# Four graph layers on eight cores: layer 1 mask and exponential sums moved between engines

## The diff under test

For items 0 to 5 the matmul that adds the mask to the score tile goes away, the next one opens the bank (`start`), and VectorE adds the mask to the tile in SBUF after the leaky relu of ScalarE and before the maximum. For items 6 to 8 the exponentials of ScalarE no longer write their sums (`accum_out`); VectorE reduces the tile afterwards, before the reciprocal that needs the sums, and a new semaphore `heads_summed` keeps the tile from being overwritten before. The fillers before the first product read a tile that VectorE zeroes at its first instruction, not the identity that GpSimd builds, and are nine. The costs in the model follow, and the numbers that lean the priorities are new (left out here), so that the orders of all engines are others.

```diff
--- before.py
+++ after.py
@@ -77,6 +77,18 @@
 LATE_STREAMS = 3
+def sums_by_dve(q):
+    return STREAM[q] >= NS
+def mask_by_dve(q):
+    return STREAM[q] < NS
 WIDE = {7: (2, 0), 8: (2, 0)}
@@ -109,10 +121,10 @@
 IDLE_PRODUCT = 213
-IDENT_READY = 1600
...
+FIRST_FILLERS = 9
...
@@ -304,7 +316,7 @@
                 deps += [att("dve", (2, "X", 0), 2)]
-            spent = {"T": cost(0, 218), "P": 748 if layer == 1 else 718, "R": cost(20, 56), "X": 690 if layer == 1 else cost(20, 168),
+            spent = {"T": cost(0, 218), "P": 748 if layer == 1 else 718, "R": cost(20, 56), "X": (430 if mask_by_dve(q) else 650) if layer == 1 else cost(20, 168),
                      "Y": 436 if layer == 1 else cost(0, 109), "O": 750, "A": 218 if layer == 1 else cost(0, 432)}[kind]
@@ -324,12 +336,14 @@
             elif kind == "X" and layer == 1:
-                task("act", part, 478, me("pe"))
-                task("dve", part, 600, me("act"))
+                task("act", part, 478, me("pe"), *([att("dve", (1, "X", u - 2), 2)] if sums_by_dve(q) and u > 1 else []))
+                task("dve", part, 1230 if mask_by_dve(q) else 600, me("act"))
                 drain[b] = me("act")
-                task("act", name(1), 1172 + 4 * 93, me("dve"))
+                task("act", name(1), 1172 if sums_by_dve(q) else 1172 + 4 * 93, me("dve"))
+                if sums_by_dve(q):
+                    task("dve", name(2), 600, me("act", 1))
             elif kind == "X":
-                task("act", part, cost(50, 107), me("pe"))
+                task("act", part, cost(50, 107), me("pe"), *([att("dve", X1, 2)] if sums_by_dve(q) else []))
                 task("dve", part, cost(70, 135), me("act"))
@@ -340,7 +354,8 @@
             elif layer == 1:
-                task("dve", part, 1520 if u < n - 1 else 1900 if n == 1 else 1790, me("pe"), *([of("pool", "more0", q)] if u else [of("act", "apply0", q)]))
+                task("dve", part, 1520 if u < n - 1 else 1900 if n == 1 else 1790, me("pe"), *([of("pool", "more0", q)] if u else [of("act", "apply0", q)]),
+                     *([att("dve", (1, "X", 2 * u + 1), 2, lag=0)] if sums_by_dve(q) else []))
                 drain[b] = of("dve", *part, lag=LAT - 900 if u < n - 1 else LAT - 1175)
@@ -372,7 +387,7 @@
         if not end:
-            n = int((start - IDENT_READY) / (2 * IDLE_PRODUCT))
+            n = FIRST_FILLERS
         if n and (not k or max(done[t] for t, _ in node_taken(k)) + LAT <= end):
@@ -483,6 +498,7 @@
         ident = sb("ident", [P, P])
+        blank = sb("blank", [P, P])
         ident_b = sb("ident_b", [P, P], BF16)
@@ -562,7 +578,7 @@
         raw_pT = {1: as_weights(prob[1][1]), 2: as_weights(result[0]), 3: as_weights(result[1])}
-        ident_ready = sem("ident_ready")
+        ident_ready, blank_ready = sem("ident_ready"), sem("blank_ready")
         dve_wrote, pool_wrote = sem("dve_wrote"), sem("pool_wrote")
@@ -580,6 +596,7 @@
             sems(n, NSTR) for n in ("att_filled", "xT_hi_ready", "parts_ready", "mtop_ready", "summed", "prob_ready"))
+        heads_summed = {s: sem(f"heads_summed_{s}") for s in range(NS, NSTR)}
         exp_ready, less_ready, y0_ready, added, normed, stored = (
@@ -841,8 +858,8 @@
                 else:
-                    pe.wait_ge(ident_ready, 1)
-                eye = ident_b if k else ident
+                    pe.wait_ge(blank_ready, 1)
+                eye = ident_b if k else blank
                 for _ in range(n):
@@ -971,10 +988,11 @@
                     row = rows[s][:, k, :]
-                    pe.matmul(bank[:], ident_b[:], neg1[p][:, g0 + k, :].unsqueeze(1).to_broadcast([P, HU, P]),
-                              start=True, stop=False, skip_group_check=True)
+                    if not mask_by_dve(q):
+                        pe.matmul(bank[:], ident_b[:], neg1[p][:, g0 + k, :].unsqueeze(1).to_broadcast([P, HU, P]),
+                                  start=True, stop=False, skip_group_check=True)
                     pe.matmul(bank[:], row, sel16[:, HU * half:HU * (half + 1), :].rearrange("r a b -> r (a b)"),
-                              start=False, stop=False, skip_group_check=True)
+                              start=mask_by_dve(q), stop=False, skip_group_check=True)
                     for h in range(HU):
@@ -1096,6 +1114,10 @@
                 if kind == "X" and phase == 0:
+                    if sums_by_dve(q) and layer == 1 and u > 1:
+                        act.wait_ge(heads_summed[s], u - 1)
+                    if sums_by_dve(q) and layer > 1:
+                        act.wait_ge(heads_summed[s], 2 * n)
                     w = HU if layer == 1 else n
@@ -1104,6 +1126,9 @@
                         e = prob[s][u % 2][:, h, :]
+                        if sums_by_dve(q):
+                            last = act.activation(e, e, ACT.Exp, bias=mtop[s][u % 2][:, h:h + 1])
+                            continue
                         last = act.activation(e, e, ACT.Exp, bias=mtop[s][u % 2][:, h:h + 1],
@@ -1154,6 +1179,7 @@
             def consts():
+                dve.memset(blank[:], 0.0).then_inc(blank_ready, 1)
                 dve.wait_ge(ident_ready, 1)
@@ -1314,8 +1340,17 @@
                     dve.wait_ge(*taken)
+                    if layer == 1 and mask_by_dve(q):
+                        e = prob[s][u % 2][:, 0:w, :]
+                        mask = neg1[ITEMS[q][0]][:, ITEMS[q][1] + u // 2, :]
+                        settle(dve.tensor_tensor(e, e, mask.unsqueeze(1).to_broadcast([P, HU, P]), ALU.add))
                     dve.tensor_reduce(mtop[s][u % 2][:, 0:w], prob[s][u % 2][:, 0:w, :], AX.X, ALU.max, negate=True).then_inc(mtop_ready[s], 1)
-                if kind == "X" and phase == 2:
+                if kind == "X" and phase == 2 and layer == 1:
+                    dve.wait_ge(prob_ready[s], nth(q, u, graphs=2, each=1))
+                    dve.tensor_reduce(zsum1[s][:, u // 2, HU * (u % 2):HU * (u % 2 + 1)], prob[s][u % 2][:, 0:HU, :],
+                                      AX.X, ALU.add).then_inc(heads_summed[s], 1)
+                elif kind == "X" and phase == 2:
                     dve.wait_ge(summed[s], nth(q, layer - 2, each=2))
@@ -1327,6 +1362,8 @@
                 if kind == "A" and layer == 1:
+                    if sums_by_dve(q):
+                        dve.wait_ge(heads_summed[s], 2 * u + 2)
                     settle(dve.reciprocal(rz[s][:], zsum1[s][:, u, :]))
```

More of the change, by code:

```diff
@@ L111 @@
 IDLE_PRODUCT = 213
-IDENT_READY = 1600
-LEAN = [[1513265, 4656678, 173881], [16253, -13034, 2244641], [-1367378, 2152529, 2588646], [-1797917, 882177, 36488], [607023, -1428411, -2147343], [629068, -2124745, 1911906], [3590359, 1646090, -778489], [-673060, 2050164, 367366], [-669447, 1013920, 369190]]
-PAIR_LEAN = [1245610, -3436, 1408674, -2018956, -2771778, 1233468, 1088886, -1244905]
+FIRST_FILLERS = 9
+LEAN = [[2299732, 4441313, -1411732], [877075, -1014255, 789929], [-1107605, 1614855, 6429045], [-5199567, 1056816, -808555], [609228, -2843329, -4229395], [1925504, -4042194, 4296688], [4520798, 2229904, 1235743], [1222897, 1653835, -1381412], [-805134, 349922, 1009523]]
+PAIR_LEAN = [2828095, -3529, 884809, -4629167, -6084983, 638309, 336902, -872776]
 LOADS = (["wT_0", "wih_0", "wih_1", "wih_2", "xT_0", "vectors", "whh_0", "whh_1", "whh_2", "x_0", "adj_0", "xT_1", "x_1", "adj_1", "wT_1", "wT_2", "bias1"]
```

## The program it belongs to

```python
for i in range(3):                                    # layer 0
    m = einsum('bnd,de->bne', h, weight[i])
    aggr = einsum('bst,bsd->btd', A, m)
    h = _gru_cell(aggr, h, w_ih, w_hh, b_ih, b_hh)
...
# layer 1, 8 heads
logit = lf[:, :, None, :] + ls[:, None, :, :]
logit = leaky_relu(logit, negative_slope=0.2)
logit = where(G[..., None] == 1, logit, -9e15)
attn = softmax(logit, axis=2)
out = einsum('bijh,bjhc->bihc', attn, h)
```

## The kernel as it stood

| what | us |
| --- | --- |
| time, median of 3 runs (416.64 to 457.43) | 416.77 |
| time of the profiled execution | 416.77 |
| its span, slowest core | 415.0 |
| spans of the 8 cores | 412.4 to 415.0 |
| TensorE busy | 404.0 (97%) |
| ScalarE busy | 274.8 (66%) |
| VectorE busy | 264.8 (64%) |
| GpSimd busy | 178.3 (43%) |

### Its profile

The page is one execution under the profiler, slowest core; times in us unless marked ns, Lnnn a source line. Parts: engine busy times, 40 slices in busy tenths (PEclk is TensorE's granted clock), DMA queues, the critical chain, the costliest instruction groups (busy, mean ns, idle before and its releaser), DMA issues.

```text
span 415.0 us, 10091 instructions; the slowest of 8 cores (412.4 to 415.0 us)
## 1 busy us (share of the span) xinstructions
PE 404.0 (97%) x3708; PEld 381.9 (92%) x3708; DVE 264.8 (64%) x676; ACT 274.8 (66%) x792; POOL 178.3 (43%) x425
## 2 busy tenths in 40 slices
PE   7999999999999999999999999999999999999993
PEld 6999999999999999999999999999999998889992
DVE  3776434765665667686646766774576567758873
ACT  2354424346788856757768866458775969999783
POOL 1052315233428244835524444651554413616665
PEclk9999999999999999999999999999999999999997
DMA  6830000110100000220000000000000000000002
GB/s 182 261 130 2 2 0 2 39 27 12 55 2 1 2 2 21 62 67 9 2 25 2 2 2 0 27 2 2 2 0 28 2 0 2 3 2 2 3 2 101
DMA packets 6815, 11.26 MB, mean 27 GB/s; under 512 B 880, under 2 KB 2288, under 8 KB 6768
## 3 DMA queue, kind: packets, MB, share of 16 engines
q1 hardware_dynamic: 6768, 10.63, 8.3%
HBM read 8.53 MB, written 2.10 MB: 26 GB/s over the span
## 4 chain that ended last, share of the span: by engine, by line
PE 94%; DVE 2%; DMA 2%; issue 1%; SPq 0%; POOL 0%; POOLq 0%; ACT 0%; DVEq 0%
PE gates_rz L789 11%; PE gates_rz L791 11%; PE gates_rz L790 11%; PE gates_ih L789 6%; PE gates_ih L790 5%; PE gates_ih L791 5%; PE node_bank L865 5%; PE node_bank L847 5%; PE att_bank L807 5%; PE att_bank L1002 3%; PE att_bank L1027 3%; PE att_bank L789 3%; PE att_bank L791 2%; PE att_bank L790 2%; PE node_bank L917 2%; PE att_bank L949 2%
## 5 line engine op out<-in xcount | busy, mean ns | idle before, releaser
L709 POOL TENSOR_TENSOR hn<-h_feat,tr 128x256 f32<-128x256 f32 x48 | 36.1, 752 | 70.9 <-ACT tr L1078 70.5
L789 PE MATMUL gates_rz<-h_hi,whh_hi 128*128 128x256 f32 x192 | 57.6, 300 | 0.5 <-issue 0.5
L789 PE MATMUL gates_rz<-u_hi,wc_hi 128*128 128x256 f32 x192 | 56.6, 295 | 0.0
L791 PE MATMUL gates_rz<-u_hi,wc_lo 128*128 128x256 f32 x192 | 53.7, 279 | 0.0
L791 PE MATMUL gates_rz<-h_hi,whh_lo 128*128 128x256 f32 x192 | 53.6, 279 | 0.0
L790 PE MATMUL gates_rz<-u_lo,wc_hi 128*128 128x256 f32 x192 | 53.6, 279 | 0.0
L790 PE MATMUL gates_rz<-h_lo,whh_hi 128*128 128x256 f32 x192 | 53.6, 279 | 0.0
L1107 ACT ACTIVATE prob<-prob,mtop 128x128 f32<-128x128 f32 x128 | 49.6, 392 | 2.8 <-DVE mtop L1317 2.7
L1251 DVE SCALAR_TENSOR_TENSOR hn<-tr,hn 128x256 f32<-128x256 f32 x48 | 22.8, 476 | 40.3 <-ACT hn L1073 40.2
L1067 ACT ACTIVATE tr<-gates_rz,half_b 128x256 f32<-128x256 f32 x48 | 22.7, 473 | 36.2 <-PE gates_rz L791 35.0
L789 PEld LDWEIGHTS gates_rz<-h_hi,whh_hi 128*128 128x128 f32 x192 | 36.2, 188 | 1.6 <-issue 1.6
(11 more groups left out here) (243 smaller groups left out, 1329.9 us busy)
## 6 DMA issues: line engine op xcount, KB each, us to landing
h_feat<-in_xT SPq DMA_DIRECT2D x8, 256.0 KB, 4.5
x_in<-in_x SPq DMA_DIRECT2D x8, 256.0 KB, 5.6
out<-result SPq DMA_DIRECT2D x7, 256.0 KB, 2.0
adj_in<-in_adj SPq DMA_DIRECT2D x8, 128.0 KB, 5.8
y<-in_wT SPq DMA_DIRECT2D x2, 256.0 KB, 5.6
xn<-in_wih SPq DMA_DIRECT2D x2, 256.0 KB, 5.0
y<-in_whh SPq DMA_DIRECT2D x2, 256.0 KB, 7.0
below<-in_wih SPq DMA_DIRECT2D x1, 256.0 KB, 3.9
```

The source lines that it names most:

```text
L709: pool.tensor_tensor(dd[c][:], h_feat[r][:, c, :], nn[c][:], ALU.subtract).then_inc(d_ready[c], 1)
L789: pe.matmul(o, w_hi, x_hi, start=start, stop=False, skip_group_check=True)
L791: return pe.matmul(o, w_lo, x_hi, start=False, stop=stop, skip_group_check=True)
```

## On the chip

Change in run time: +4.6%.

| what | before | after |
| --- | --- | --- |
| median of the runs, us | 416.72 (4 runs) | 436.07 (435.37 to 436.17, 4 runs) |
| ratio to before | | 1.0461, 95% interval 1.0445 to 1.0478 |
| spans of the 8 cores, us | 412.4 to 415.0 | 432.4 to 434.2 |
| mean granted clock of the cores | 0.994 to 0.998 | 0.926 to 0.929 |
| TensorE busy, slowest core, us | 404.0 | 425.6 |

The kernel became 4.6% slower. The lower clock of some or all cores is in this case what the change brought and what is studied, so the runs that show it are used here and not set aside.

A forecast was written before the change was run, and what follows sets the result against it. The prediction took TensorE to bound the body, and latency and ScalarE the last 60 us. It gave 416.8 - 5.2 + 1 - 2 - 1 as 408.8, then 409.5 us with something held back for rebuilt orders; range 405.5 to 414.0.

The forecast's parts named there:

- Filling the gap should bring that quicker pace forward ... I count 1 us: At the start: closing TensorE's idle time from 4.01 to 5.19 us brings the folds' quicker pace sooner, 1 us won.
- strongest way to slower: In the body: 16 us of VectorE additions all fall before a gate's update, whose next matmuls wait; 424.9 us.
- The 1 us priced for delayed handoffs: In the body: handoffs of gates that wait behind a VectorE mask addition, 1 us lost.
- about 5.2 us off the path: In the body: 24 mask matmuls at 0.21 to 0.23 us each leave TensorE, which sets the time there.
- I count 2 us won: In the last 60 us: ScalarE drops 6.1 us of accumulator reads, VectorE takes 5.4 us of reductions; 2 us won.
- hold something back: Whole kernel: an allowance for the rebuilt orders, by which the stated sum of 408.8 became 409.5 us.

## Afterwards

### Why the prediction was wrong

**Outcome.** The prediction said 409.5 us, 405.5 to 414.0; measured were 436.07 us against 416.72 us. The main cause is the start. With nine first fillers in place of five TensorE reaches the fold matmuls (the products of weights ahead of all real work) without a gap or nearly so, and all eight cores are at full pace, 1.89 us for eight of these matmuls, by 7.9 us. Then the granted clock of every core falls to 0.81, between 9.5 and 11.5 us, and comes back 162 us later. With the five old fillers put back and everything else changed, the kernel took 414.79 us, 21.3 us less, at clock 1.00; with the nine new fillers put alone into the kernel before it took 437.19 us.

**The step that failed: "Filling the gap should bring that quicker pace forward ... I count 1 us" won.** The first half is true: the gates began at 11.8 to 12.3 us over the eight cores in place of 12.1 to 14.0 us. The sign of the whole is wrong, 21 us lost. The forecast took the granted clock of 1.00 in the old profile as given under any start, and the 1.18 us in which TensorE waited for its first load as waste. Starting five fillers only at 3.10 us, so that they ran into the folds, cost as much: 436.27 us. The zeroed tile is not to blame: five zeroed fillers took 414.61 us, nine of the identity 436.25 us.

**Not the gap in itself.** Two cores of the changed kernel had a gap of 0.30 and 0.75 us and fell; with the five fillers begun at 3.10 us six cores had none and kept the clock. Over the eight profiled executions the cores fall in pairs, and the ten pairs that fell are those in which both cores began their second set of folds by 7.91 us; in each of the 22 others one core began it at 7.92 us or later. This is an order read from the traces, not a tested cause.

**What the lower clock costs.** In the gates the start-to-start time of the 128x256 matmuls is 0.133 us at 0.81 (12.25 to 13.58 us for ten) against 0.115 us at 1.00 (14.23 to 15.38 us for ten). Over the 162 us of lower clock this takes 162 x (1 - 0.115/0.133) = 21.9 us. It agrees with the 21.3 us by which the fillers differ, and with one execution of the kernel before with nine fillers, in which cores 2 and 3 kept the clock and took 413 us where the six others took 434 to 435 us. A clock of 0.81 of 2.4 GHz is 1.94 GHz, between the two levels of 1.2 and 2.4 GHz. The Trainium skill, "TensorE: Matmul & The Clock Gate", part 1, "Seeing it yourself", describes such a state: a peak-current limiter at 13/16 of the clock, which is 0.8125, for a die with three or more cores in dense matmuls, within about 5 to 20 us of the third core's start, held while the load lasts. Three things agree: the level, the onset at 9.5 to 11.5 us, and that all four cores of each die work. Three do not, and here the measurement decides: in the kernel before, eight cores run dense matmuls for 330 us at 1.00; the cores fell in pairs (with the five fillers begun at 3.10 us 0 and 1 alone, while 2 and 3 of the same die kept 0.996 and 0.999); and in the changed kernel the clock came back at 171.8 to 174.0 us with TensorE still busy all the time.

**The forecast's strongest way to slower, 16 us of additions that delay the gates, did not happen.** It named a time of 424.9 us by another cause. With the old fillers and all other changes kept, the kernel took 419.97 us with the mask back on TensorE and 414.79 us with it on VectorE: 5.2 us in favour of the move, or 4.7 us when each is compared with the kernel before timed beside it (416.86 and 416.42 us). The body gives 4.9 us (medians of the eight cores, 338.2 and 333.3 us). The additions took 0.71 us each and 17.1 us in all. The 1 us priced for delayed handoffs does not show: TensorE's time for the 24 matmuls was put at 5.0 to 5.5 us, so it is less than 1 us and may be 0.

**The term "about 5.2 us off the path", for 24 mask matmuls that TensorE no longer runs, was right** within about half a microsecond, as the same pair of runs shows.

**The term "I count 2 us won" in the end, from the moved sums, was wrong.** From the last transposing matmul of layer 0 to the end there are 65.5 us before and 65.8 us with the change and the old fillers. ScalarE lost 32 accumulator reads there (0.19 us each), VectorE took eight reductions of 0.67 us, and TensorE has 36 more filler records. No run moved the sums alone, so how much each of them took is open.

**The rebuilt orders, for which the prediction meant to hold something back, cost about 3.1 us together with the moved sums.** In fact nothing was held back: the terms 416.8 - 5.2 + 1 - 2 - 1 add up to 409.6 us, not to the 408.8 us of the prediction, so the forecast of 409.5 us has no term for the orders. The kernel with the old fillers and the mask on TensorE differs from before by the orders, the sums and the zeroing of one tile only, and is 0.8% slower (1.0065 to 1.0095), in the body: 338.2 against 335.0 us, medians of the eight cores. On core 7, where it is 338.3 against 335.5 us, 17 more filler records are some 1.0 us (ten take 0.56 us), and TensorE's idle time in that stretch grew from 0.95 to 1.73 us; about 1 us of these 2.8 us is not accounted for. So with a start that keeps the clock the change brings about 5 us by the mask and loses about 3 us by the rest, 1.6 us in all (measured 414.79 against 416.42 us), not 7.

### What to carry to other kernels

Read the granted clock of every core before any other row, and when it differs, look at what TensorE did in the microseconds ahead of the fall, not at the stage where the time is lost: here four more filler products at the start decided over 21 us spread over 162 us. Fillers ahead of the work are part of the kernel's load; change their number alone, with all else fixed, and look at all cores and at several executions. When work is taken off the engine that sets the time and the orders are rebuilt in the same step, measure the two apart: here the one gave about 5 us and the other took back about 3.

### What the runs showed of the hardware that was not expected

- A third level of TensorE's clock, 0.81, comes by start and not by how dense the body is. With fillers that run into the folds every execution took over 435 us (4 of 4, 6 of 6, 5 of 5, 9 of 9). With a gap nearly all took 414 to 421 us: 4 of 4, 4 of 4 and 5 of 6 with the change, and 18 of 19 for the kernel before; the two others took 435.81 and 457.43 us. The first of these shows clocks of 0.926 and 0.924 on cores 2 and 3, the mark of the same fall; for the second no cause is shown.
- It comes by pairs of cores: in all 38 executions of changed kernels and of the kernel before with new fillers, wherever a core has the lower clock its neighbour (0 and 1, 2 and 3, 4 and 5, 6 and 7) has it too. In the changed kernel the two cores of a pair fall within 0.3 us of each other. One pair is enough for the whole loss, since the slowest core sets the time. A pair fell only where both of its cores were at the second set of folds by 7.91 us; why it takes both stays open.
- It ends while the load goes on: on the 20 cores that fell in profiled executions the clock came back 162 to 164 us after its fall, with TensorE busy. One execution without a profile, of 474.69 us, shows that it need not: there cores 4 to 7 had a mean clock of 0.814 to 0.825 over the whole kernel.
- At 92 to 96 us core 7 of the kernel after shows clocks of 0.59 and 0.50 (the level of 1.2 GHz) for some 4 us with TensorE busy (windows below), amid the stretch at 0.81. Just before, from 89.5 us to 92.3 us, it ran 16 small matmuls of two columns, 1.11 us for each eight, with six of 256 columns between. The seven other cores show 0.81 from 92 to 96 us. The body of core 7 took 356.7 us against 354.8 to 355.8 us on these, so the price is, as an estimate, 1 to 2 us. No run looked into it.

```profile
92.00:94.00 2.00, 2.00 (x12) 2.00 (x12) 1.01 (x5) 0.14 (x1) 0.00 (x0) 0.59 0.23 64
94.00:96.00 2.00, 2.00 (x12) 2.00 (x10) 0.00 (x0) 0.70 (x2) 0.68 (x2) 0.50 0.00 0
96.00:98.00 2.00, 2.00 (x17) 2.00 (x17) 1.14 (x3) 1.58 (x4) 1.92 (x2) 0.81 0.00 0
```
